# A token-choice stage reordered: paced row gathers, an earlier count, later loads, and extra matmuls at stage ends

## The diff under test

- Gathers: the first four are issued at once, each later gather t waits until item t - 4 has had its up matmuls. Scatters are issued after the gathers they follow in the new common order. Rows are turned and stored one slot tile at a time.
- Order at the start of a token-choice stage: ScalarE stores the turned x first, then normalises, and issues the stores of the normalised rows itself, on its own DMA queue. TensorE counts the tokens behind a quarter of the shared up product in f (before: behind four quarters); in d the count comes ahead of turning the normalised rows. The numbering comes behind one quarter of the second unit's product. The count has its own place in PSUM.
- VectorE copies the first experts' weights and picks the first rows before it computes the items' masks.
- Stage d: all eight routed experts are loaded first; the next stage's weights wait until all gathered rows are turned.
- The result is read back and stored in five pieces (1, 1, 2, 2, 2 tiles) in place of four.
- Extra matmuls without use for the result (`keep_warm`): 9 at the end of em, 3 and 3 around the last turns of the expert-choice stages a and c; four in place of eight in d.

```diff
@@ -273,12 +273,8 @@
 
...
     x, mean, rstd, ident, route_ = T["x"], T["mean"], T["rstd"], T["ident"], T["route"]
-    LAG, STAGE, CUR, EARLY = 2, 5, 3, 3
-
-    TURNS = [(0,), (1,), (2,), (3,), (4, 5), (6, 7), (8, 9, 10, 11), (12, 13, 14, 15)]
-    TURN_OF = {t: b for b, turned in enumerate(TURNS) for t in turned}
-    TURN_AT = {turned[0] - 1: b for b, turned in enumerate(TURNS) if turned[0]}
-    RELOADS = 4
+    LAG, STAGE, CUR, AHEAD = 2, 5, 3, 4
+    RELOADS = [slice(0, 1), slice(1, 2), slice(2, 4), slice(4, 6), slice(6, 8)]
     with ExitStack() as ctx:
...
@@ -303,7 +299,7 @@
...
         ps_h, ps_y, ps_g = n.ps("ps_h", [P, FC, UW]), n.ps("ps_y", [P, UNITS, UW]), n.ps("ps_g", [P, 2, UW])
         ps_lg, ps_mean = ps_y[:, 1, 0:TILES * E].rearrange("p (t e) -> p t e", e=E), ps_y[:, 0, 0:E]
-        ps_cnt, ps_no = ps_g[:, 0, 0:(TILES + 1) * E].rearrange("p (t e) -> p t e", e=E), ps_g[:, 1, 0:SLOT_TILES]
+        ps_cnt, ps_no = ps_y[:, 0, 0:(TILES + 1) * E].rearrange("p (t e) -> p t e", e=E), ps_g[:, 1, 0:SLOT_TILES]
...
         @block.sync
         def _(sp):
@@ -331,32 +324,32 @@
                 sp.dma_start(S["routed"][:, e, 0, :], up).then_inc(S["s_routed"][e], 16)
                 sp.dma_start(S["routed"][:, e, 1, :].rearrange("p (c d) -> p c d", c=FC), down).then_inc(S["s_routed"][e], 16)
 
-            for e in range(EARLY if first_time else 0):
+            for e in range(E if first_time else 0):
                 load_routed(e)
-            for u in range(UNITS):
-                sp.wait_ge(s_xn, u + 1)
-                sp.dma_start(xn_rows[u * UT * P:(u + 1) * UT * P, :].rearrange("(t p) d -> p t d", p=P), xn[:, tiles(u), :]).then_inc(s_rows, 16)
-            for e in range(EARLY, E if first_time else 0):
-                load_routed(e)
+            if loads:
+                sp.wait_ge(s_gT, SLOT_TILES)
             for dst, src, done in loads:
                 sp.dma_start(dst, src).then_inc(done, 16)
             sp.wait_ge(s_down, 1)
             sp.wait_ge(s_sc, 16 * SLOT_TILES * (ran + 1))
-            for i in range(RELOADS):
-                rows = slice(piece(i).start * P * PLACES, piece(i).stop * P * PLACES)
-                sp.dma_start(yb[:, piece(i), :, :].rearrange("p t k d -> p t (k d)"), y_rows[rows, :].rearrange("(t p k) d -> p t (k d)", p=P, k=PLACES)).then_inc(s_yb[i], 16)
+            for piece, landed in zip(RELOADS, s_yb):
+                rows = slice(piece.start * P * PLACES, piece.stop * P * PLACES)
+                sp.dma_start(yb[:, piece, :, :].rearrange("p t k d -> p t (k d)"), y_rows[rows, :].rearrange("(t p k) d -> p t (k d)", p=P, k=PLACES)).then_inc(landed, 16)
             if loads:
                 sp.wait_ge(*loaded)
             if store is not None:
 
-                for i in range(RELOADS):
+                for i, piece in enumerate(RELOADS):
                     sp.wait_ge(s_added, i + 1)
-                    sp.dma_start(store[0][:, piece(i), :], x[:, piece(i), :]).then_inc(store[1], 16)
-                sp.wait_ge(store[1], 16 * RELOADS)
+                    sp.dma_start(store[0][:, piece, :], x[:, piece, :]).then_inc(store[1], 16)
+                sp.wait_ge(store[1], 16 * len(RELOADS))
...
         @block.gpsimd
         def _(pool):
             def gather(t):
+
+                if t >= AHEAD:
+                    pool.wait_ge(s_hup, t - AHEAD + 1)
                 pool.indirect_dma_start(xg[:, t, :], None, xn_rows[:, :], bass.IndirectOffsetOnAxis(source[:, t:t + 1], 0)).then_inc(s_xg[t], 16)
 
             def scatter(t):
@@ -373,11 +366,12 @@
             pool.memset(ys[:, :], 0.0).then_inc(s_zero, 1)
             pool.wait_ge(s_rows, 16 * UNITS)
             pool.wait_ge(s_idx, 1)
-            for t in range(SLOT_TILES):
-                gather(t)
             pool.wait_ge(s_zero, 1)
-            for t in range(SLOT_TILES):
-                scatter(t)
+            for step in range(SLOT_TILES + E + LAG + AHEAD):
+                if step < SLOT_TILES:
+                    gather(step)
+                if 0 <= step - E - LAG - AHEAD < SLOT_TILES:
+                    scatter(step - E - LAG - AHEAD)
             if pool_last:
...
@@ -414,7 +408,7 @@
             def shared_down(i, t):
                 pe.wait_ge(s_gelu, (i + 1) * FC)
                 if t == 0:
-                    pe.wait_ge(s_both, 1)
+                    pe.wait_ge(s_base, 1)
                     pe.wait_ge(s_in, 1)
...
-                pe.wait_ge(s_xnT, 1)
+                pe.wait_ge(s_xT, 1)
                 pe.matmul(ps_cnt[:, :, :], stack[:, 0, :], both[:, :, :], start=True, stop=False, skip_group_check=True)
...
                     ins = pe.matmul(ps_cnt[:, t + 1:, :], stack[:, 1, :], both[:, t, :].unsqueeze(1).to_broadcast([P, TILES - t, E]), start=False, stop=t == TILES - 1, skip_group_check=True)
@@ -446,13 +440,11 @@
                 if b >= 2:
                     pe.wait_ge(s_xgT, b - 1)
                 if b == 0:
-                    pe.wait_ge(s_base, 1)
+                    pe.wait_ge(s_xnT, 1)
                 if b == 1:
                     pe.wait_ge(s_idx, 1)
-                for k, t in enumerate(TURNS[b]):
-                    pe.wait_ge(s_xg[t], 16 * (ran + 1))
-                    ins = pe.transpose(ps_g[:, b % 2, k * P:(k + 1) * P], xg[:, t, :], ident[:, :])
-                ins.then_inc(s_gT, 1)
+                pe.wait_ge(s_xg[b], 16 * (ran + 1))
+                pe.transpose(ps_g[:, b % 2, 0:P], xg[:, b, :], ident[:, :]).then_inc(s_gT, 1)
 
...
@@ -484,34 +476,29 @@
             if first_time:
                 pe.wait_ge(s_centred, 1)
             route(0)
+            route(1)
             if known:
                 turn_xn(0)
-                route(1)
-                shared_up(0, range(FC))
+                shared_up(0, range(1))
                 count_tokens()
-                turn_xn(1)
-                shared_up(1, range(FC))
-                number_slots()
-                before = 4
             else:
-                route(1)
-                keep_warm(pe, T, ps_h[:, 0, :], 8)
+                keep_warm(pe, T, ps_h[:, 0, :], 4)
+                count_tokens()
                 turn_xn(0)
-                count_tokens()
-                turn_xn(1)
-                shared_up(0, range(FC))
-                shared_up(1, range(FC // 2))
-                number_slots()
-                shared_up(1, range(FC // 2, FC))
-                before = 2
-            for i, t in fill[:before]:
+                shared_up(0, range(1))
+            shared_up(0, range(1, FC))
+            turn_xn(1)
+            shared_up(1, range(1))
+            number_slots()
+            shared_up(1, range(1, FC))
+            for i, t in fill[:2]:
                 shared_down(i, t)
             turn_rows(0)
             for j in range(ITEMS + LAG):
-                if j in TURN_AT and j:
-                    turn_rows(TURN_AT[j])
-                if before + j < len(fill):
-                    shared_down(*fill[before + j])
+                if 1 <= j < SLOT_TILES - 1:
+                    turn_rows(j + 1)
+                if j + 2 < len(fill):
+                    shared_down(*fill[j + 2])
                 if j < ITEMS:
                     up(j)
                 if j == 0:
...
                 act.activation(xnT[:, u, :], ps_g[:, u, :], ACT.Copy).then_inc(s_xnT, 1)
 
-            def shared_gelu(i):
-                for c in range(FC):
+            def shared_gelu(i, chunks):
+                for c in chunks:
                     act.wait_ge(s_up, i * FC + c + 1)
                     act.activation(h[i][:, c, :], ps_h[:, c, :], ACT.Gelu).then_inc(s_gelu, 1)
 
             def store_rows(b):
                 act.wait_ge(s_gT, b + 1)
-                first, width = TURNS[b][0] * P, len(TURNS[b]) * P
-                act.activation(xgT[:, first:first + width], ps_g[:, b % 2, 0:width], ACT.Copy).then_inc(s_xgT, 1)
+                act.activation(xgT[:, b * P:(b + 1) * P], ps_g[:, b % 2, 0:P], ACT.Copy).then_inc(s_xgT, 1)
 
             def routed_gelu(j):
                 act.wait_ge(s_hup, j + 1)
@@ -551,29 +537,32 @@
                     act.wait_ge(s_yr, j - LAG)
                 act.activation(hr[j % (LAG + 1)][:, :], ps_h[:, j % (LAG + 1), :], ACT.Gelu).then_inc(s_hr, 1)
 
+            def keep_rows(u):
+
+                act.wait_ge(s_xn, u + 1)
+                act.dma_start(xn_rows[u * UT * P:(u + 1) * UT * P, :].rearrange("(t p) d -> p t d", p=P), xn[:, tiles(u), :]).then_inc(s_rows, 16)
+
+            store_x(0)
+            store_x(1)
+            normalise(0)
+            keep_rows(0)
             act.activation(warm[:, :], ident[:, 0:1], ACT.Gelu)
             if known:
-                normalise(0)
-                store_x(0)
-                store_x(1)
                 store_xn(0)
                 normalise(1)
-                shared_gelu(0)
-                store_xn(1)
             else:
-                store_x(0)
-                store_x(1)
-                normalise(0)
```

(51 more changed lines are left out.)

## The program it belongs to

```python
def _L1_ffn_ref(x, shared_up, shared_down, routed_up, routed_down, router_w):   # H=128, F=512, 8 experts, 2 per token
    shared_out = gelu(x @ shared_up[0]) @ shared_down[0]
    probs = softmax(x @ router_w)                       # 8 experts
    top_k_prob, top_k_idx = top_k(probs, 2)
    gates = einsum('bsk,bske->bse', top_k_prob, one_hot(top_k_idx, 8))
    routed_out = sum(gates[..., e:e + 1] * (gelu(x @ routed_up[e]) @ routed_down[e]) for e in range(8))
    return shared_out + routed_out + x

x = x + 0.5 * _L0_ffn_ref(_layernorm(x), ...)           # stage a: expert choice
x = x + _L0_attn_ref(_layernorm(x), ...)                # stage b: attention
x = x + 0.5 * _L0_ffn_ref(_layernorm(x), ...)           # stage c: expert choice
x = x + 0.5 * _L1_ffn_ref(_layernorm(x), ...)           # stage d: token choice
x = x + _L1_attn_ref(_layernorm(x), ...)                # stages ec, em: attention, and its projection and MLP
x = x + 0.5 * _L1_ffn_ref(_layernorm(x), ...)           # stage f: token choice
```

## Where the time went without the edit

| | us |
|---|---|
| median of 3 runs (range) | 608.72 (605.4 to 609.77) |
| the profiled execution, its own time | 608.19 |
| its span, slowest core (7) | 606.3 |
| spans of cores 0 to 3 | 582.8, 580.6, 588.2, 584.0 |
| spans of cores 4 to 7 | 604.3, 601.0, 594.5, 606.3 |
| TensorE busy, core 7 | 486.0 (80%) |
| VectorE busy, core 7 | 357.1 (59%) |
| ScalarE busy, core 7 | 259.7 (43%) |
| GpSimd busy, core 7 | 204.9 (34%) |

### Its profile

The page is one execution under the profiler, slowest core; times in us unless marked ns, Lnnn a source line. Parts: engine busy times, 40 slices in busy tenths (PEclk is TensorE's granted clock), DMA queues, the critical chain, the costliest instruction groups (busy, mean ns, idle before and its releaser), DMA issues. The chain is left out here.

```text
span 606.3 us, 10536 instructions; the slowest of 8 cores (580.6 to 606.3 us)
## 1 busy us (share of the span) xinstructions
PE 486.0 (80%) x3624; PEld 420.1 (69%) x3624; DVE 357.1 (59%) x1176; ACT 259.7 (43%) x489; POOL 204.9 (34%) x208
## 2 busy tenths in 40 slices
PE   3299987999874899887599928999998876848990
PEld 3199966777643799774589916888886655648990
DVE  2758967677636648654046547767785464513653
ACT  1259714767652257433033303566655314303330
POOL 3764935010007035352703637011000022270361
PEclk9989978999995779968699979899999995977997
DMA  7412100101000000048400120011000000120013
GB/s 183 129 40 71 61 26 18 36 20 35 19 1 0 1 2 2 1 125 232 103 5 19 36 87 19 18 33 23 18 19 1 2 2 17 31 52 5 18 41 117
DMA packets 29817, 25.30 MB, mean 42 GB/s; under 512 B 4831, under 2 KB 26099, under 8 KB 29766
## 3 DMA queue, kind: packets, MB, share of 16 engines
q1 hardware_dynamic: 27718, 20.44, 12.5%
q0 software_dynamic: 2048, 4.20, 2.4%
HBM read 17.29 MB, written 3.67 MB: 35 GB/s over the span
## 5 line engine op out<-in xcount | busy, mean ns | idle before, releaser
L868 DVE CUSTOM_DVE_ANT_0 ec_sums<-ec_ps_s,k_within 128x256 f32<-128x256 f32 x128 | 48.3, 420 | 20.8 <-PE ec_ps_s L1049 20.1
L862 DVE TENSOR_REDUCE b_mx<-b_ps_s 128x2 f32<-128x512 f32 x64 | 43.1, 687 | 19.7 <-PE b_ps_s L1049 19.7
L1235 ACT ACTIVATE ec_pT<-ec_ps_t 128x512 f32<-128x512 f32 x64 | 38.2, 599 | 33.4 <-PE ec_ps_t L1071 32.3
L1235 ACT ACTIVATE b_pT<-b_ps_t 128x512 f32<-128x512 f32 x64 | 37.9, 597 | 22.4 <-PE b_ps_t L1062 21.7
L1062 PE MATMUL b_ps_t<-b_qm,b_kz 128*128 128x256 f32 x128 | 36.3, 319 | 4.3 <-DVE b_qm L876 2.0
L1062 PE MATMUL ec_ps_t<-ec_qm,ec_kz 128*128 128x256 f32 x128 | 36.7, 318 | 1.0 <-DVE ec_qm L876 0.7
L1049 PE MATMUL b_ps_s<-b_kz,b_qs 128*128 128x256 f32 x128 | 32.9, 291 | 2.9 <-DMA b_kz<-b_ks 1.9
L1049 PE MATMUL ec_ps_s<-ec_kz,ec_qs 128*128 128x256 f32 x128 | 32.9, 290 | 2.7 <-DMA ec_kz<-ec_ks 1.5
L1062 PEld LDWEIGHTS b_ps_t<-b_qm,b_kz 128*128 128x128 f32 x128 | 23.4, 190 | 13.9 <-ACT b_pT L1235 6.2
L465 PE MATMUL d_ps_h<-d_cur,d_stage 128*128 128x128 f32 x184 | 26.6, 290 | 6.7 <-issue 6.0
L1575 POOL TENSOR_SCALAR c_spread<-k_time,c_tg_sum 65x256 fp32r<-65x256 f32 x16 | 19.8, 1244 | 34.6 <-DVE c_tg_sum L1714 21.6
(11 more groups left out here) (593 smaller groups left out, 1501.6 us busy)
## 6 DMA issues: line engine op xcount, KB each, us to landing
k_rawstack<-in_L_ffn_w SPq DMA_DIRECT2D x12, 256.0 KB, 3.3
k_routed<-in_L_ffn_routed_up SPq DMA_DIRECT2D x8, 256.0 KB, 4.6
k_routed<-in_L_ffn_routed_down SPq DMA_DIRECT2D x8, 256.0 KB, 5.9
b_kz<-b_ks SPq DMA_DIRECT2D x28, 64.0 KB, 2.0
ec_kz<-ec_ks SPq DMA_DIRECT2D x28, 64.0 KB, 2.0
k_va<-in_c_sel SPq DMA_DIRECT2D x2, 512.0 KB
w_raw<-in_L_ffn_w SPq DMA_DIRECT2D x4, 256.0 KB, 5.3
d_h<-y_rows SPq DMA_DIRECT2D x4, 256.0 KB, 3.5
```

The lines of the kernel that those rows point to most:

```text
L862: ins = dve.tensor_reduce(mx[:, u, :], ps_s[:, head % 2, :, :], AX.X, ALU.max)
L868: ins = dve.tensor_tensor_reduce(sums[:, head % 2, c, :], ps_s[:, head % 2, c, :], dist["within"][:, c, :], 1.0, LOWEST, ALU.add, ALU.max, ...
L1235: act.activation(pT[:, head % (QUADS * HG), :, :], ps_t[:, head % 2, :, :], ACT.Exp, scale=SM_SCALE).then_inc(sem["probs"], 1)
```

## Forecast, written ahead of the run

TensorE bounds the token-choice item loops when fed; cores that aren't fed set the time. Sum: 608.7 - 11 (f) - 9 (d) - 2 (count) - 3 (order, clock) - 1 (a, c ends) - 0.5 (read-back) + 2 (ramp) = 584 us, range 571 to 597.

## On the chip

Faster: a run takes 4.0% less time than it did.

| | before | after |
|---|---|---|
| median, us (range; runs) | 609.25 (605.4 to 614.66; 4) | 581.42 (580.88 to 588.06; 4) |
| after / before, 95% interval | | 0.960 (0.948 to 0.973) |
| span of the slowest core, us | 606.3 | 579.4 |
| median span, cores 0 to 3 | 583.4 | 577.7 |
| median span, cores 4 to 7 | 602.7 | 574.4 |

The account below looks back on a forecast made before the run.

Parts of the forecast that it names:

- Holes closed: Token-choice stages f and d: spacing gathers by items and moving the next stage's loads takes 11 us off f, 9 off d.
- The evidence for the gathers: Stage f: TensorE busy 3.30 of 13 us on core 7 during seven gathers, 12.34 on core 0 at the same moment.
- The mechanism named, instruction fetches held up: Stage f, core 7: the run of gathers delays instruction fetching, costing about 9.7 us idle and some 2 at lower clock.
- Both waits in d, 4.8 and 6.0 us: Stage d: same kind of hole as in f, under gathers and large loads; 9 of 10.8 us would go.
- Start of f: Start of stage f: earlier count saves some 2 us of waiting; ScalarE's new order and the held-up clock give 3 more.
- The clock: Nine extra matmuls hold it up at f's start, within 3 us shared with ScalarE's order; ends of a and c, about 1.
- Read-back in five pieces: Reading back the result: smaller first pieces give some 0.5 us.
- Small waits in the ramp: Ramp of stages d and f: reordered loads and paced gathers may leave small waits, costing 2 us over both stages.
- The strongest way to the other side: Holes from cores' instruction fetches stay; late paced gathers add 0.5 us to each of 32; about 618 us. Slower: 0.03.

## Review

### Why the prediction was right, and where its steps were off

The change was forecast to bring 25 us, to 584 us; it brought 27.8, to 581.42 us. The main cause is as forecast: gathers issued back to back by GpSimd, 16 in a row some 1.25 us apart, hold up TensorE and ScalarE on the four cores of one half of the chip, and the pace of one gather per item ends that. With the gathers put back to back and all else of the change kept, the kernel took 607.1 us, against 608.1 before on the same chip; with the pace alone put into the kernel before (rows turned one slot tile at a time with it), 589.6. So the pace is worth 18.5 us by itself, and without it the rest brings 1 to 3 us to the slowest core. On top of the pace the rest brings some 5 to 8 us (ratio to before 0.960 against 0.969), of which d's loads are the part that the runs show.

Point by point:

- **Holes closed, 20 us forecast (11 in f, 9 in d).** Right in sum, with d made of two parts. Behind the numbering of the slots the slower half went from 72.2 us to 60.9 (the same cores) or 62.4 (the half that is now the slower) in f, and from 73.7 us to 61.6 or 62.4 in d. Ten extra gathers in a row that nothing reads opened a hole of the same kind on one half of the chip, TensorE busy 0.20 us of 5, so it is the gathers' doing.
- **The evidence for the gathers was weaker than it read.** TensorE busy 3.30 of 13 us on core 7 was set beside 12.34 of 13 on core 0 "at the same moment". But core 0 ran earlier: its gathers were issued from 516.0 to 536.6 us, and the stretch compared begins at 537. In the right one, 525 to 537 us, core 0 was busy all of the time, so the contrast holds, and with it that the gathers alone don't make a hole: it takes the half of the chip too.
- **The mechanism named, instruction fetches held up, isn't supported.** In the hole on core 7 TensorE issued an instruction each 0.73 us until 549.1 us, but blocks of instructions landed on the larger queue at 525 and 558 us only, at the same place of the loop as on a core without a hole. What it is in the chip that the gathers take from TensorE and ScalarE, whether GpSimd's issuing or the transfers themselves, and why it strikes one half only, stays open; it was cores 0 to 3 on one chip and cores 4 to 7 on another.
- **Both waits in d, 4.8 and 6.0 us on core 7, were read as one kind of hole.** The 4.8 us stood before the first turn of gathered rows, where the other seven cores waited 3.6 to 10.4 us for the gathers' DMA: most likely the same wait, behind large loads. The moved loads are thus a cause of their own, on all cores: with the next stage's loads issued early the kernel took 588.7 us, and d was 2.6 to 7.0 us longer on each core, with a wait of 5.1 us for the first gathered rows on core 1 in place of 0.2. The half that had no holes gained this too, 67.6 to 62.4 us in d.
- **Start of f, 5 us forecast (2 for the earlier count, 3 for ScalarE's order and the clock).** This step failed. The numbering comes 2.2 us earlier, but the shared expert's matmuls that were moved behind it are then done inside the item loop: on cores without a hole, the way from the last turn of the stage ahead to the last read-back of f took 97.3 us before (38.7 + 58.6) and 97.2 to 99.0 after, and 97.3 with the gathers back to back and all else changed. Nothing is gained. The error was to count a wait ahead of the gathers as time off the end, though the same work of TensorE only changed sides.
- **The clock.** The nine extra matmuls ahead of f buy nothing: TensorE still idles 4.7 us before f, f's first windows run at a granted clock of 0.50 with and without them, and the way to the numbering takes 36.5 against 36.6 us. Around the end of c the extra matmuls are worth 1 us of d's start, as forecast for both such places together, though against the kernel before that stretch only went from 20.6 to 20.4 us. For a's end nothing shows: stage b starts at 91.1 us with them and 91.6 without, and at 90.9 in the kernel before with the pace alone, which has none.
- **Read-back in five pieces, 0.5 us forecast.** The first addition starts 4.5 us after the last scatter in place of 5.2, but the last one no sooner (9.9 to 10.2 us, 9.6 to 9.9 before). Nothing is gained at the end.
- **Small waits in the ramp, 2 us forecast.** The pace alone costs 0 to 1.2 us in f: 58.6 us on two cores and 59.8 on four, against 58.6 before on cores without a hole.
- **The strongest way to the other side**, that the holes stay and each paced gather lands late for 618 us, fell: the waits for picked rows are 3.0 us in f and 1.5 in d on the slowest core, and no hole is left on any core.

The total came right although one forecast gain (the start of f) didn't come: d gave 2 to 3 us more than forecast, with the loads counted as part of a hole, and the slowest core gained 3 us more than the mean of its half (26.9 against 24). That these balance is luck.

### What to carry to other kernels

A train of indirect DMAs isn't free for engines that don't need its data: issue each when the work that uses it draws near, four ahead here (581.4 us) and not eight (587.6), and look at every core, as the cost falls on some only. Waits on several engines at once while GpSimd issues DMAs, with releaser "issue" or "remote" (an event that the profile has no instruction for), are the sign. A wait of one core is best read beside the same instruction on the other cores, and in each core's own time. And work moved behind a milestone makes the milestone early, not the end: measure to the end of the stage.

### What the runs showed of the hardware that was not expected

- In a hole TensorE creeps, on core 7 of the kernel before at one instruction per 0.73 us, where it otherwise issues a weight load and matmul every 0.11 us (0.89 us for eight); ScalarE issues nothing for 15 us, and VectorE stood idle for up to 9.1 us without a releaser. GpSimd keeps its pace.
- The size grows with the train: 16 gathers in a row cost some 14 us in f (75.0 against 60.7 us between the halves), eight cost 5, four nothing that shows. With 16, the long waits of TensorE begin 7 to 14 us after the train's start and end within 5 us of its last gather.
- It strikes the four cores of one half of the chip, in both token-choice stages; the other half, with the same train at nearly the same rate (16 gathers in 20.2 us, 19.1 on the half with holes, mean of f with the gathers put back to back), shows nothing.
- The hole drags the clock down: TensorE's granted clock was 0.50 to 0.70 in the windows in and just behind it.
